# Attention and expert layer on one core: the first layer norm is applied to a transposed copy of the input by GpSimd

## The edit

The host hands over x a second time, with the features first (`x_t`), and each pair of it is loaded into the place that held the normalised rows. The statistics are taken one pair earlier than before. TensorE turns each row's factor and shift, as a column repeated 128 times, so that four transposes a pair give tiles in which every partition holds the same row of 128 values; they go to PSUM bank 0 (B, in the third row of its order). ScalarE copies the four tiles to SBUF in one instruction (A). GpSimd multiplies and then adds them in place in four instructions a pair (T0 to T3). ScalarE's H becomes the Relu of the result, and VectorE's H makes the low part from SBUF. The eight transposes of the rows and ScalarE's two A instructions a pair go. The passes for the first pairs have other orders, one more pass is unrolled, V1' stands earlier in ScalarE's order, and STORED falls from five to three, so that thirteen groups stay in SBUF; the room for them comes from a smaller `dynamic_dma_scratch_size`.

```diff
-WORK, SUMS, OUTS, SQUARE, ADJ, SMALL = 0, 24 * KB, 40 * KB, 128 * KB, 132 * KB, 134 * KB + 32
+WORK, SUMS, OUTS, SQUARE, ADJ, SMALL = 0, 24 * KB, 40 * KB, 144 * KB, 148 * KB, 150 * KB + 32
...
     STACKS = 16 * 3 * R
     PROBT_SLOTS = 8
 
-    x_in, h = x1_in[:, 0:2], x1_in[:, 2:4]
+    x_in = x1_in[:, 0:2]
+    hT_raw = x1_in[:, 2:4].rearrange("f s n -> f (s n)").rearrange("f (k g n) -> f k g n", k=KC, g=2)
     w_lo = place("w_lo", [N, 3, KC, D], WORK, F32R)
...
+    rstd_shift = place("rstd_shift", [128, 2, 2, N], OUTS + 88 * KB)
...
 
 
-    PE_ORDER = """I0 H1' O0'
+    PE_ORDER = """I0 O0'
                   I1 Q0
-                  I2 W4' W5' W6' W7' Q1
+                  I2 W4' W5' W6' W7' B Q1
                   I3 Q2
                   I4 Q3
                   I5 O1'
                   I6 W0 W1 W2 W3 V0
-                  I7 H0 V1"""
+                  I7 V1"""
 
     ACT_ORDER = """H1' C6' E0
                    C7' E1
-                   C0 Q0 O1' V1' E2
-                   Q1 C1 E3
+                   V1' C0 Q0 O1' E2
+                   A Q1 C1 E3
                    Q2 C2 E4
                    Q3 C3 E5
-                   C4 A0 O0 E6
-                   A1 V0 C5 H0 E7"""
+                   C4 O0 E6
+                   V0 C5 H0 E7"""
 
     DVE_ORDER = """R7' L0 H1' B0
                    R0 L1 X0' B1
-                   L2 R1 Q0 O1' N0 B2
-                   R2 L3 Q1 N1 B3
-                   M R3 L4 Q2 B4
+                   L2 R1 Q0 O1' B2
+                   R2 L3 Q1 N0 B3
+                   R3 L4 Q2 N1 B4
                    R4 Q3 L5 B5
-                   L6 R5 X1' B6
+                   L6 R5 M X1' B6
                    O0 R6 L7 H0 B7"""
 
-    POOL_ORDER = "P7' D1' P0 P1 P2 P3 G P4 D0 P5 P6"
-
-    SP_ORDER = "K1' X J Z1' Y0' Z0 K0 Y1'"
-    AHEAD = {"sp": dict(X=2, J=1, K=1), "pe": dict(Q=1, V=1, H=2), "act": dict(Q=1, V=1, H=2, A=2, K=1),
-             "dve": dict(Q=1, H=2, N=2, M=2), "pool": dict(G=2, D=1)}
-
-    START = {("act", -2): "U0 A0 A1 H0", ("act", -1): "H1' U1 U2 U3 U4 U5 Q0 Q1 U6 U7 Q2 Q3 A0 A1 K V0 H0",
-             ("act", 0): "V1' H1' E0 E1 C0 Q0 E2 Q1 C1 E3 Q2 C2 E4 Q3 C3 E5 C4 A0 O0 E6 A1 V0 C5 H0 E7",
-             ("dve", -2): "N0 N1 M U0 H0", ("dve", -1): "H1' U1 U2 U3 U4 U5 N0 N1 Q0 Q1 U6 Q2 U7 M Q3 H0",
-             ("sp", 0): "K1' X J Z1' Y0' Z0 W K0 Y1'",
+    POOL_ORDER = "P7' D1' P0 P1 P2 T0 P3 T2 P4 T1 P5 T3 D0 P6 G"
+
+    SP_ORDER = "K1' X J T Z1' Y0' Z0 K0 Y1'"
+    AHEAD = {"sp": dict(X=3, T=2, J=1, K=1), "pe": dict(Q=1, V=1, B=2), "act": dict(Q=1, V=1, H=2, A=2, K=1),
+             "dve": dict(Q=1, H=2, N=3, M=3, T=2), "pool": dict(G=3, D=1, T=2)}
+
+    START = {("act", -2): "A U0 H0", ("act", -1): "H1' U1 U2 U3 U4 U5 Q0 Q1 A U6 U7 Q2 Q3 K V0",
+             ("act", 0): "V1' H0' H1' E0 E1 C0 Q0 E2 A Q1 C1 E3 Q2 C2 E4 Q3 C3 E5 C4 O0 E6 V0 C5 H0 E7",
+             ("dve", -2): "N0' N1' M' T1 T3 U0 H0", ("dve", -1): "H1' U1 N0' N1' M' U2 U3 U4 U5 Q0 Q1 U6 Q2 U7 Q3",
+             ("dve", 0): """H0' H1' N0' N1' M' L0 B0 L1 B1 R0 L2 R1 Q0 B2 R2 L3 Q1 N0 B3 R3 L4 Q2 N1 B4
+                           R4 Q3 L5 B5 L6 R5 M B6 O0 R6 L7 H0 B7""",
+             ("pe", -1): "Q0 Q1 B Q2 Q3 V0 V1",
+             ("pool", -2): "G' T0 T2", ("pool", -1): "G' T0 T2 T1 T3",
+             ("pool", 0): "G' D0' D1' P0 P1 P2 T0 P3 T2 P4 T1 P5 T3 D0 P6 G",
...
-    Q_BANK, V_BANK, O_BANK, H_BANK = (1, 2, 0, 1), (1, 0), (2, 2), (2, 1)
+    Q_BANK, V_BANK, O_BANK, STATS_BANK = (1, 2, 0, 1), (1, 0), (2, 2), 0
...
+
     def exists(pair):
...
             body(i)
-        for i in (PAIRS - 2, PAIRS - 1, PAIRS):
+        for i in (PAIRS - 3, PAIRS - 2, PAIRS - 1, PAIRS):
             body(i)
 
 
     def sync(sp, front):
         sp.dma_start(x_in[:], x[0:2].rearrange("g n f -> n g f")).then_inc(x_loaded, 16)
-        for n, w in enumerate(weights):
-            if n >= 3:
-                sp.wait_ge(w_split, 2 * (n - 2))
-            sp.dma_start(raw_weights(n), w.rearrange("(k p) f -> p k f", p=128)).then_inc(w_loaded[n], 16)
+        sp.dma_start(hT_raw[:], xT[0]).then_inc(xT_loaded, 16)
+
+        def load_weight(n):
+            sp.dma_start(raw_weights(n), weights[n].rearrange("(k p) f -> p k f", p=128)).then_inc(w_loaded[n], 16)
+
+        for n in range(3):
+            load_weight(n)
...
+                        sp.wait_ge(*((bn_done, 2 * PAIRS), (hT_split, 2 * PAIRS))[half])
                         sp.dma_start(x1_in[:, 2 * half:2 * half + 2], x1_dram[2 * half:2 * half + 2].rearrange("g n f -> n g f")).then_inc(x1_loaded[half], 16)
+                elif token == "U":
+                    sp.wait_ge(w_split, 2)
+                    load_weight(3)
                 elif token == "W":
                     for e, loaded in enumerate(w_raw_loaded):
                         sp.dma_start(w_raw[:, e].bitcast(F32), expert_w[e].rearrange("(k p) f -> p k f", p=128)).then_inc(loaded, 16)
+                elif token == "T" and not (isinstance(j, int) and j == 0):
+                    wait(sp, hT_split, 2 * j)
+                    sp.dma_start(hT_raw[:], xT[bass.ds(j, 1)].rearrange("a f k g n -> f (a k) g n")).then_inc(xT_loaded, 16)
                 elif token == "X" and not (isinstance(j, int) and j == 0):
-                    wait(sp, h_ready, 2 * j)
+                    wait(sp, bn_done, 2 * j)
                     sp.dma_start(x_in[:], x[bass.ds(2 * j, 2)].rearrange("g n f -> n g f")).then_inc(x_loaded, 16)
                 elif token == "J":
...
+                    wait(pool, stats_turned, j)
                     nc.gpsimd.tensor_tensor(rstd[:], var_eps[:], minus_half[:], ALU.pow).then_inc(rstd_ready, 1)
                     wait(pool, rstd_ready, j + 1)
                     nc.gpsimd.tensor_tensor(shift[:], neg_mean[:], rstd[:], ALU.mult).then_inc(shift_ready, 1)
+                elif token == "T":
+                    g = k % 2
+                    part = rstd_shift[:, k // 2, g].unsqueeze(1).to_broadcast([128, KC, N])
+                    if k < 2:
+                        wait(pool, xT_loaded, 16 * (j + 1))
+                        wait(pool, stats_spread, j + 1)
+                        nc.gpsimd.tensor_tensor(hT_raw[:, :, g], hT_raw[:, :, g], part, ALU.mult).then_inc(hT_scaled, 1)
+                    else:
+                        wait(pool, hT_scaled, of_pool(j, 2 * j + g + 1))
+                        nc.gpsimd.tensor_tensor(hT_raw[:, :, g], hT_raw[:, :, g], part, ALU.add).then_inc(hT_shifted, 1)
                 elif token == "D":
                     wait(pool, adj_loaded, 16 * (j + 1))
...
+                    wait(act, stats_turned, j + 1)
+                    wait(act, hT_shifted, of_pool(j, 2 * j))
+                    if isinstance(j, int) and j == 1:
+                        act.wait_ge(first_shifted, 1)
+                    nc.scalar.activation(rstd_shift[:].rearrange("p s g n -> p (s g n)"), bank[:, STATS_BANK],
+                                         ACT.Copy).then_inc(stats_spread, 1)
                 elif token == "H":
-                    wait(act, h_transposed, 2 * j + k + 1)
-                    nc.scalar.activation(hT_hi[:, :, k], bank[:, H_BANK[k]].rearrange("p (c n) -> p c n", n=N),
-                                         ACT.Copy).then_inc(hT_hi_ready, 1)
+                    if isinstance(j, int) and j == 0 and k == 1:
+                        act.wait_ge(first_shifted, 1)
+                    else:
+                        wait(act, hT_shifted, of_pool(j, 2 * j + k + 1))
+                    wait(act, v_projected, 2 * (j - 1) + k + 1)
+                    nc.scalar.activation(hT_hi[:, :, k], hT_raw[:, :, k], ACT.Relu).then_inc(hT_hi_ready, 1)
 
...
+                elif token == "T":
+                    part = rstd_shift[:, k // 2, 1].unsqueeze(1).to_broadcast([128, KC, N])
+                    if k == 1:
+                        dve.wait_ge(xT_loaded, 16)
+                        dve.wait_ge(stats_spread, 1)
+                        nc.vector.tensor_tensor(hT_raw[:, :, 1], hT_raw[:, :, 1], part, ALU.mult).then_inc(first_scaled, 1)
+                    else:
+                        dve.wait_ge(first_scaled, 1)
+                        nc.vector.tensor_tensor(hT_raw[:, :, 1], hT_raw[:, :, 1], part, ALU.add).then_inc(first_shifted, 1)
                 elif token == "N":
                     wait(dve, x_loaded, 16 * (j + 1))
...
-                    nc.vector.tensor_tensor(hT_lo[:, :, k], bank[:, H_BANK[k]].rearrange("p (c n) -> p c n", n=N),
-                                            hT_hi[:, :, k], ALU.subtract).then_inc(hT_split, 1)
+                    nc.vector.scalar_tensor_tensor(out=hT_lo[:, :, k], in0=hT_raw[:, :, k], scalar=0.0, in1=hT_hi[:, :, k],
+                                                   op0=ALU.max, op1=ALU.subtract).then_inc(hT_split, 1)
 
         run(dve, body)
...
-                    if exists(j + 2):
-                        wait(pe, *((hT_split, 2 * (j + 2) + 1), (qk_split, 4 * (j + 2) + 2))[k])
```

(76 more changed lines are left out.)

## What the kernel has to compute

```python
h = jnp.maximum(_layernorm(x, axis=-1), 0.0)
x = x + _L0_gnn_ref(h, adj, adj, Wq, Wk, Wv, Wo)
h = jnp.maximum(_layernorm(x, axis=-1), 0.0)
x = x + _L1_gnn_ref(h, adj, router_w, router_b, expert_w, gamma, beta)

# _L0_gnn_ref(x, spatial, edge, ...): per head
a = einsum('bhnd,bhmd->bhnm', q, k) * scale + (spatial + edge)[:, None]
a = where(any(a != 0, axis=-1, keepdims=True), a, -inf)
p = softmax(a); p = where(isnan(p), 0, p)
o = einsum('bhnm,bhmd->bhnd', p, v)          # then o @ Wo.T

# _L1_gnn_ref(x, adj, ...)
top1 = argmax(x.mean(axis=1) @ router_w + router_b)
out = einsum('bnm,bmk->bnk', adj, einsum('bnh,bhk->bnk', x, expert_w[top1]))
# mean and variance of out over all graphs and nodes of each expert
y = relu((out - mean[top1]) * rsqrt(var[top1] + eps) * gamma[top1] + beta[top1])
```

## The kernel as it stood

| what | value |
|---|---|
| median of 3 runs | 1417.8 us (1416.02 to 1418.52) |
| the profiled execution's own time | 1428.02 us |
| its span in the trace | 1426.3 us, 38122 instructions |
| PE busy | 1380.2 us (97%) |
| PEld busy | 1227.8 us (86%) |
| DVE busy | 1122.9 us (79%) |
| ACT busy | 1003.5 us (70%) |
| POOL busy | 445.5 us (31%) |
| mean granted TensorE clock | 0.984 of full speed |

### Its profile

One profiled execution on the slowest core, in us unless ns is written; L12 is line 12 of the kernel. 1 busy time (PEld: TensorE's weight loads), 2 busy tenths in 40 slices (PEclk: granted clock), 3 DMA queues, 4 the chain that ended last, 5 costly groups with the idle time before them and its releaser, 6 DMA issues.

```text
span 1426.3 us, 38122 instructions
## 1 busy us (share of the span) xinstructions
PE 1380.2 (97%) x11138; PEld 1227.8 (86%) x11139; DVE 1122.9 (79%) x2697; ACT 1003.5 (70%) x3153; POOL 445.5 (31%) x532
## 2 busy tenths in 40 slices
PE   7899999999999999999999999999979999999987
PEld 7788999999999999999989999999968888888865
DVE  5677888888888888888888888888788777776776
ACT  4667777777777777777777777777786656665487
POOL 0232333332333333233333323233334445444100
PEclk9899999999999999999999999999979999999999
DMA  5955665556666665555666665555644432222997
GB/s 183 251 148 148 155 164 148 136 136 149 156 157 156 156 161 150 138 136 147 156 157 156 156 160 152 140 136 145 178 110 147 159 118 85 90 76 84 322 405 293
DMA packets 141992, 228.26 MB, mean 160 GB/s; under 512 B 18548, under 2 KB 34932, under 8 KB 141940
## 3 DMA queue, kind: packets, MB, share of 16 engines
q1 hardware_dynamic: 133540, 211.12, 54.2%
q10 hardware_dynamic: 8400, 16.52, 3.1%
HBM read 88.10 MB, written 38.80 MB: 89 GB/s over the span
## 4 chain that ended last, share of the span: by engine, by line
PE 87%; DVE 3%; ACT 2%; issue 2%; SPq 2%; ACTq 1%; DMA 1%; DVEq 0%; POOL 0%; POOLq 0%
PE bank L51 48%; PE out_ps L51 12%; PE probT_ps L473 9%; PE scores_ps L470 5%; PE o_ps L492 4%; PE z_even_ps L1026 2%; PE z_odd_ps L1026 2%; PE bank L533 2%; SPq L286 2%; ACT sums L865 1%; DMA stack<-qk 1%; ACTq L632 1%; PE out_ps L1098 1%; PE router_ps L1036 1%; DVE logits L401 1%
## 5 line engine op out<-in xcount | busy, mean ns | idle before, releaser
L51 PE MATMUL bank<-w_hi 128*128 128x256 f32 (+1 forms) x2560 | 564.3, 313 | 2.2 <-DVE w_hi L450 2.2
L342 ACT ACTIVATE prob<-logits,neg_max 128x128 f32<-128x128 f32 x1024 | 400.5, 395 | 144.8 <-DVE neg_max L406 143.3
L302 POOL TENSOR_TENSOR prob<-prob,norm 128x512 f32<-128x512 f32 x256 | 266.8, 1042 | 720.0 <-DVE norm L417 720.0
L51 PEld LDWEIGHTS bank<-w_hi 128*128 128x128 f32 x2560 | 419.6, 193 | 34.7 <-issue 13.8
L51 PE MATMUL bank<-w_hi,w_lo 128*128 128x256 f32 x1024 | 291.4, 285 | 0.0
L401 DVE SCALAR_TENSOR_TENSOR logits<-scores_ps,adj 128x512 f32<-128x512 f32 x256 | 176.8, 690 | 91.1 <-PE scores_ps L470 84.3
L470 PE MATMUL scores_ps<-stack 96*128 96x128 f32 x1024 | 211.0, 293 | 18.3 <-DMA stack<-qk 8.4
L470 PEld LDWEIGHTS scores_ps<-stack 96*128 96x128 f32 x1024 | 200.8, 207 | 32.1 <-issue 17.5
L473 PE MATMUL probT_ps<-ident,prob 128*128 128x128 f32 x1016 | 223.6, 295 | 0.0
L51 PEld LDWEIGHTS bank<-w_hi,w_lo 128*128 128x128 f32 x1024 | 197.8, 193 | 0.0
L342 ACT ACTIVATION_READ_ACCUMULATOR prob<-logits,neg_max 128x1 f32 x1024 | 195.7, 191 | 0.0
(11 more groups left out here) (149 smaller groups left out, 2327.2 us busy)
## 6 DMA issues: line engine op xcount, KB each, us to landing
stack<-qk SPq DMA_DIRECT2D x762, 128.0 KB, 2.3
x_in<-in_x SPq DMA_DIRECT2D x32, 512.0 KB, 3.5
x_res<-in_x SPq DMA_DIRECT2D x64, 256.0 KB, 2.9
x_dram<-x_res SPq DMA_DIRECT2D x64, 256.0 KB, 2.8
x_in<-x_dram SPq DMA_DIRECT2D x32, 512.0 KB, 3.6
y<-outs ACTq DMA_DIRECT2D x15, 1024.0 KB, 10.9
out_dram<-outs SPq DMA_DIRECT2D x20, 256.0 KB, 2.1
outs<-out_dram SPq DMA_DIRECT2D x5, 1024.0 KB, 10.4
```

The costliest lines, as they stand in the source:

```text
L51: last = nc.tensor.matmul(out, a, b, start=(n == 0), stop=(n == len(terms) - 1))
L302: nc.gpsimd.tensor_tensor(prob[:, slot], prob[:, slot], norm[:, slot].unsqueeze(2).to_broadcast([N, R, N]), ALU.mult).then_inc(normed, 1)
L342: last = nc.scalar.activation(prob[:, slot, r], logits[:, slot, r], ACT.Exp, bias=neg_max[:, slot, r:r + 1], accum_out=row_sum[:, slot, r: ...
```

## Timing with the edit

The edit cost 2.3% of the run time.

The changed kernel took 1450.4 us (1449.2 to 1451.2), the kernel before 1418.2 us in the same comparison: a ratio of 1.0228 [1.0215, 1.0241], 32 us slower. The forecast was 1401 us.

A forecast was written before the change was run, and what follows sets the result against it. The prediction took TensorE to bound the attention loop and transfers the last stage. From 1417.8 us it took 14 for transposes and 5 for reads, added 2 at the start: 1401 us, range 1390 to 1415.

The forecast's parts named there:

- TensorE sets the pace of the loop, so only its own work or a new wait of it counts: Attention loop: TensorE, busy 987 of 1000 us, sets the pace, so only its own work or new waits count.
- Eight transposes a pair become four, which gives 14 us: Attention loop on TensorE: old transposes hold some 28 us; half return as turns of the statistics, gaining about 14 us.
- No new wait in the steady loop: Attention loop: GpSimd's new operations, 133 us in all, fit beside 720 us of its waiting, so no new wait.
- The strongest way to be slower: GpSimd's new operations come late and hold the scalings, 1433 us: Attention loop: late GpSimd operations ahead of the scalings make TensorE wait about 1 us a pass, 32 us in all.
- GpSimd's operations at 1042 ns: GpSimd in the loop: four new 128x512 operations a pair at 1042 ns each, 4.2 us a pair, 133 us in all.
- Two reads of 1 MB less give 5 us at the end: Last stage, taken as transfer-bound: two 1 MB reads fall away, worth about 5 us at 404 GB/s.
- 2 us more at the start: Start: 0.5 MB more loaded ahead of the weights and a longer chain to the first projection cost 2 us.

## Afterwards

### Why the prediction was wrong

The forecast was 1401 us and faster; the changed kernel took 1450.4 us against 1418.2, 2.3% slower. The main cause is two new waits of TensorE in each pass of the attention loop, both made by where steps were put and not by how much work they are: the turns of the statistics (B) right behind W7', the last product of probabilities and `v`, and VectorE's statistics step M beside GpSimd's new operations. With both steps moved (the turns into the middle of the projection Q1, which was cut in two for it), the kernel took 1411.2 us: 39.2 us came back, and the change was then 0.5% faster than the kernel before (ratio 0.9946 [0.9927, 0.9965]).

- *TensorE sets the pace of the loop, so only its own work or a new wait of it counts.* Right. It was busy for 987 of 1000 us before and for 956 after, and a pass went from 32.13 to 33.12 us.
- *Eight transposes a pair become four, which gives 14 us.* Right in mechanism, close in size. The transposes took 0.71 us of a pass, start to start, and the turns that replaced them 0.38. With both waits removed a pass takes 31.73 us, 0.39 us less than before: 10.5 us over the 27 passes of the loop, and 13.6 us from the first product W of the whole layer to the last.
- *No new wait in the steady loop.* This is the step that failed: there were two, together 1.7 us of a pass. It was argued from how much time GpSimd had free, and not from the semaphores that the new steps wait on and what stands just ahead of them in each order.
  - The turns write the PSUM bank from which ScalarE's V1' copies, and V1' overwrites what W4' to W7' read. The order on TensorE was W7', then the turns: a round trip through ScalarE with nothing in between. It cost 0.94 us a pass. With the turns in the middle of Q1, twelve matmuls later, the kernel took 1431.9 us, 18.6 us less; the net gain was 0.62 us a pass because the cut in Q1 and the wait of the next projection, Q2, for the spread statistics cost 0.32 us. This could be read from the kernel: the wait of B on `v_copied`, the wait of V1' on `applied`, and the tokens W7' and B side by side.
  - VectorE's M stood between R5 and R6, which make the factors of the scalings P5 and P6, where GpSimd runs P5 and then T3, an addition of the new kind. Two of its instructions on 128x2 values grew from 0.17 and 0.16 us to 0.80 and 1.27 us and ended when GpSimd's ended, within 0.03 us. R6 came late and the scaling P6 with it, so I0, the first step of the next pass on TensorE, waited for it; this wait and the longer I0 and I1 made 0.75 us a pass. With M moved to a gap of VectorE the kernel took 1430.2 us, 20.3 us less.
- *The strongest way to be slower: GpSimd's new operations come late and hold the scalings, 1433 us.* Right that TensorE would wait for probabilities and lose time, wrong on the way there. With GpSimd's four operations cut to one column each, 0.19 us instead of 1.29, and nothing moved, a pass took 32.35 us, exactly as with them whole and M moved. GpSimd's time and order by themselves cost the loop nothing; the scalings were late because VectorE was.
- *GpSimd's operations at 1042 ns.* They took 1290 to 1296 ns, 5.2 us a pass instead of 4.2. This had no effect by itself, as the run with nearly empty operations shows.
- *Two reads of 1 MB less give 5 us at the end.* Wrong. With five groups stored again, on top of both moves, the kernel took 1408.1 us, no slower than the 1411.2 us with three; the last stage lasted 87.8 us with five and 88.2 with three. The term was read from a trace whose execution took 1428.0 us where the median was 1417.8; a second trace of the same kernel has a last stage of 85.2 us instead of 92.1, with ScalarE busy for 19.6 to 19.9 of 20 us in it. The idle time of the compute engines (ScalarE busy for 17.3 to 17.7 of 20 us) that made the first trace's last stage look bound by transfers alone is not in the second.
- *2 us more at the start.* About right: the first W starts at 63.7 us, and with both steps moved at 64.3, against 62.0 and 60.5 in the two traces before.

On the second wait the Trainium skill, "SBUF — State Buffer", section "Who interferes with whom", says that VectorE and GpSimd arbitrate for one pair of ports as an exclusive lock, that `tensor_scalar` can take that pair, and that whoever comes second blocks until the other has ended. The trace agrees: the `tensor_scalar` lines 71 and 73 were held until the end of GpSimd's instruction, 804 and 1272 ns on average, and line 73 fell to 164 ns when the GpSimd operation beside it was made short.

The list of waits undercounts what TensorE loses. It showed 0.32 us a pass at I0, since idle time counts from the modelled end of the last matmul; the gaps from start to start showed 0.48 us there and 0.27 us more over I0 and I1, and moving M gave 0.77 us. The chain of waits misled as well: it ran down GpSimd's queue, 18% GpSimd and 46% "issue", and the run with nearly empty GpSimd operations shows that their time was not what held the loop.

With both steps moved, the forecast's terms can be held against traces: the loop gave 13.6 us where 14 were put, the start cost 3.8 us instead of 2, and the last stage was 3.0 us longer (88.2 us against 85.2) instead of 5 us shorter. These are single traces, held against the second trace of the kernel before, so a microsecond or two of them is not resolved. What bounds the last stage when less is read back stays open.

### What to carry to other kernels

When a step is put into an in-order queue, write down what it waits for and what that in turn waits for; if the answer is the instruction just ahead in the same queue, the round trip is paid in full each pass, however small the step (0.94 us here, for 0.38 us of work). Moving work to GpSimd can hold instructions of VectorE too (0.16 us became 1.27 here): look at which of them will run at that moment, and keep steps that others wait for away from it. And before a term is read from a stage of a trace, compare the profiled execution's time with the median: 10 us too many, as here, sit in some stage, and a saving read from that stage may not exist.

### What the runs showed of the hardware

- A VectorE `tensor_scalar` on 128x2 values took 0.16 to 0.17 us by itself, 0.80 us beside a GpSimd operation of 1.04 us and 1.27 us beside one of 1.29 us; moving the two of them, 1.7 us of stretch a pass, was worth 20 us in the kernel, and with GpSimd's four operations nearly empty the second took 0.16 us again, the first still 0.80, and the pass the same 32.35 us.
- GpSimd's multiplication with a tile broadcast along the middle axis took 1.30 us for 128x512 float32, its scaling with one value per row and head 1.04 us.
